# Who adds the residual: VectorE instead of an identity product, in three turns and in half of the last down product

## The chip, the core and the metric

The kernel runs on one core of a Trainium2 chip. The metric is the device time of one execution in microseconds. PE is TensorE, DVE is VectorE, ACT is ScalarE, POOL is GpSimd and SP is SyncE.

## What is computed

One layer over 1024 tokens of 256 channels. A recurrent attention block (token shift, five mixed inputs, projections r, k, v, g, a decay, a linear recurrence over four heads, a group norm, a gate) ends in an output projection; then a residual and a layer norm, a feed-forward block with Hadamard rotations, and again a residual and a layer norm:

```python
out = out * g
attn = einsum('bta,ca->btc', out, W_o)
x = layernorm(x + attn)                        # the first residual
h = silu(x_gate) * x_up                        # x_up, x_gate from the rotated x
ffn = fwht(h * SU_dp) / SCALE @ W_down.T * (Wscale_dp * SCALE)
x = layernorm(x + ffn)                         # the second residual
```

## The kernel before, in words

Tokens are worked in G = 4 turns of 256, numbered g = 0 to 3; J = 2 halves of 128 tokens make a turn. Each engine runs a list of instructions written out by hand, and semaphores join the lists. An engine starts its instructions in the order of its list, so what stands behind a waiting instruction waits too. The feed-forward work runs one turn later, in rounds: round r belongs to the tokens of turn r - 1, so rounds 1 to 3 lie inside turns 1 to 3, and round 4 (r = G) follows turn 3, with no attention work beside it. `first_turn`, `turn(1)` and `late_turn(2)`, `late_turn(3)` hold the order for every engine.

**The first residual.** In turn g, PE transposes the group-normed heads (L1330), ACT scales them (L636), and DVE multiplies by the gate and writes `og` (`gate`, L903). PE then multiplies `og` by `W_o` into PSUM bank 2 (`w_o`, L1342). In turns 0, 2 and 3 `w_o` is called with `add_x=True`: ahead of the wait for `og` PE puts x itself into the bank, as a product of the identity with the tile `xtok` (L1338), and the W_o products add to it. DVE then takes the moments of the sum straight from PSUM (`moments1`, L917, L867, L870), POOL makes the reciprocal root (`rsqrt1`, L441), and DVE writes y (`norm1`, L928). In turn 1 `residual1` is used instead: DVE adds `xtok` to the bank and writes the tile `res` in SBUF (L910), and moments and norm read `res`.

**Behind y.** PE transposes y (`y_transpose`, L1369), ACT takes one half (`y_signed`, L644), DVE makes the butterfly `yu` (L959, L960), and PE rotates it (`rotate_x`, L1375), with which the next round starts. What PE has in its list between `w_o` and `y_transpose` differs by turn. Turn 0: `mix_gate(2)`, `dec1(2)`, `channels(2, "k")`. Turn 2: two down products, `v(3)`, `channels(3, "g")`. Turn 3: five down products of round 2 and four steps of `down(3, 0)`.

**The second residual.** In rounds 1 to 3 DVE adds y to the down product and writes `res2`, which is the same tile as `res` (`residual2`, L985). In round 4 PE does it: `down` is called with `add_y=True` for both halves j, and an identity product with y (L1416) opens each half, ahead of 24 matmuls (L1423). Each half then goes through `moments2`, `rsqrt2` on POOL (L446), `norm2` (L1000) and a store of its own. The down matmuls wait for `hl_ready`, the low part of h, which POOL writes (`h_low`, L459).

A product of two f32 operands is two matmul records in the trace, the products of the `_hi` and `_lo` parts (type fp32r) one each.

Of the kernel before, what the change touches and what calls it, by code (L numbers as in the profile page):

```python
# [32 lines left out]
CH = C // P  # L33
# [99 lines left out]
def build(nc, d):  # L133
    with ExitStack() as ctx:  # L134
# [209 lines left out]
        def y(r):  # L344
            return y_of[:, r % 3]
# [435 lines left out]
        def _(dve):  # L781
# [123 lines left out]
            def residual1(g):  # L905

                dve.wait_ge(wo_psum, g + 1)
                dve.wait_ge(xtok_loaded, 16 * g + 16)
                wait_last(dve, y_ready, g)
                nc.vector.tensor_tensor(res[:], halves(WO_BANK), xtok[:], ALU.add).then_inc(res_ready, 1)  # L910
                dve.wait_ge(res_ready, g)
                moments1(g, res[:])

            def moments1(g, a):
# [65 lines left out]
            def residual2(r):  # L980

                dve.wait_ge(dn_psum, r + 1)
                dve.wait_ge(out_ready, r)
                dve.wait_ge(y_ready, r)
                nc.vector.tensor_tensor(res2[:], halves(DOWN_BANK[r]), y(r), ALU.add).then_inc(res2_ready, 1)  # L985

            def moments2(r, a, added, j0=0, j1=J):
# [16 lines left out]
            def first_turn():  # L1004
                level(0, 0)
                rotate_down(1, 1)
                level(0, 1)
                level(0, 2)
                mix(1, 0)
                level(0, 3)  # L1010
                mix(1, 1)
                level(0, 4)
                mix(1, 2)
                level(0, 5)
                mix(1, 3)
                level(0, 6)
                token_mix(2)
                state(0, 0)
                scale_down(0)
                mix(1, 4)  # L1020
                group_norm(0)
                state(0, 1)
                group_norm_apply(0)
                gate(0)
                mix(2, 0)
                mix(2, 1)
                r_u_k(1)
                moments1(0, halves(WO_BANK))
                mix(2, 2)
                norm1(0, halves(WO_BANK))  # L1030
                mix(2, 3)
                mix(2, 4)
                y_butterfly(1)
# [26 lines left out]
            def late_turn(g):  # L1060

                x_low(g)
                if g == G - 1:
                    moments2(g - 2, res2, res2_ready)
                for n in range(7):
                    it = (None, 0, 1, 2, None, 3, 4)[n]
                    level(g, n, None if it is None else lambda: swiglu(g, it))
                    if g == G - 1 and n == 1:
                        norm2(g - 2, res2)
                swiglu(g, 5)  # L1070
                state(g, 0)
                swiglu(g, 6)
                group_norm(g)
                if g < G - 1:
                    state(g, 1)
                swiglu(g, 7)
                group_norm_apply(g)
                if g < G - 1:
                    r_u_k(g + 1)
                gate(g)  # L1080
                moments1(g, halves(WO_BANK))
                norm1(g, halves(WO_BANK))
                if g == G - 1:
                    residual2(g - 1)
                y_butterfly(g + 1)
                if g < G - 1:
                    residual2(g - 1)
# [24 lines left out]
            for it in range(IT):  # L1112
# [5 lines left out]
                    moments2(G - 1, res2, res2_ready)  # L1118
                elif it == 5:
                    norm2(G - 1, res2)  # L1120
            for j in range(J):

                moments2(G + j, halves(LAST_BANK[j]), dn_psum, j, j + 1)
                norm2(G + j, halves(LAST_BANK[j]), j, j + 1)


        @block.tensor
        def _(pe):
# [202 lines left out]
                                                   norm[:, j, c * P:(c + 1) * P], ident)  # L1331
                last.then_inc(nT_psum, 1)

            def w_o(g, add_x=False):
                if add_x:
                    pe.wait_ge(norm_ready, g + 1)
                    pe.wait_ge(xtok_loaded, 16 * g + 16)
                    nc.tensor.matmul(bank[WO_BANK][:], ident, flat(xtok[:]), start=True, stop=False)  # L1338
                pe.wait_ge(og_ready, g + 1)
                for j in range(J):  # L1340
                    for c in range(CH):
                        last = nc.tensor.matmul(half(WO_BANK, j), og[:, c, j * Q:(j + 1) * Q], proj["o"][:, c],  # L1342
                                                start=c == 0 and not add_x,
                                                stop=c == CH - 1 and (j == J - 1 or not add_x))
                last.then_inc(wo_psum, 1)


# [63 lines left out]
                    last.then_inc(dn_psum, 1)  # L1411

            def down(r, j, first=0, end=IT, b=DOWN_BANK[3], add_y=False):
                if add_y:
                    pe.wait_ge(res2_ready, 3)
                    nc.tensor.matmul(half(b, j), ident, y(r)[:, j], start=True, stop=False)  # L1416
                if r == 3:
                    pe.wait_ge(wd_lo_ready, 4)
                for it in range(first, end):
                    if j == 0:  # L1420
                        pe.wait_ge(hl_ready, IT * r + it + 1)
                    for hp, wp in ((1, 0), (0, 1), (0, 0)):
                        last = nc.tensor.matmul(half(b, j), hs[hp][:, it, j * Q:(j + 1) * Q], wd[wp][:, it],  # L1423
                                                start=it == 0 and hp == 1 and not add_y,
                                                stop=it == IT - 1 and hp == wp == 0)
                if end == IT and (j == J - 1 or add_y):
                    last.then_inc(dn_psum, 1)

            constant = flat(proj["k"][:])
# [1 line left out]
            def first_turn():  # L1431
                keep_warm(2, constant)
                diagonal(0)
                level(0, 0)
                loaded("W_g")
                channels(0, "g", g_psum)
                level(0, 1)
                z(1)
                level(0, 2)
                mix_tiled(1)  # L1440
                level(0, 3)
                pe.wait_ge(A_copied, 3)
                keep_warm(2, constant)
                level(0, 4)
                dec1(1)
                level(0, 5)
                channels(1, "k", k_psum)
                level(0, 6)
                dec2(1)
                k_transpose(0, True)  # L1450
                chunk(0, 0, True)
                rotate_down(0)
                mix_gate(1)
                chunk(0, 1, True)
                v(1)
                z(2)
                norm_transpose(0)
                channels(1, "r", r_psum)
                mix_tiled(2)
                loaded("W_o")  # L1460
                w_o(0, add_x=True)
                mix_gate(2)
                dec1(2)
                channels(2, "k", k_psum)
                y_transpose(1)
                dec2(2)
# [29 lines left out]
            def late_turn(g):  # L1496

                rotate_x(g)
                diagonal(g)
                at = 0  # L1500
                for n in range(7):
                    level(g, n)
                    to = at + (12, 9, 9, 9, 9, 9, 9)[n]
                    while at < to:
                        it, first = divmod(at, 12)
                        end = min(12, first + to - at)
                        up_gate(g, it, first, end)
                        at += end - first
                it, first = divmod(at, 12)
                k_transpose(g, False)  # L1510
                chunk(g, 0, False)
                up_gate(g, it, first)
                up_gate(g, 6)
                down_whole(g - 1, 0, 0, 2)
                chunk(g, 1, False)
                up_gate(g, 7)
                down_whole(g - 1, 0, 2, 7)
                norm_transpose(g)
                if g < G - 1:
                    channels(g + 1, "r", r_psum)  # L1520
                down_whole(g - 1, 0, 7)
                down_whole(g - 1, 1, 0, 3)
                w_o(g, add_x=True)
                if g < G - 1:
                    down_whole(g - 1, 1, 3, 5)
                    v(g + 1)
                    channels(g + 1, "g", g_psum)
                    y_transpose(g + 1)
                    down_whole(g - 1, 1, 5)
                else:  # L1530
                    down_whole(g - 1, 1, 3)
                    down(g, 0, 0, 4)
                    y_transpose(g + 1)
                    down(g, 0, 4)
# [25 lines left out]
            for it in range(IT):  # L1560
                up_gate(G, it)
            for j in range(J):
                down(G, j, b=LAST_BANK[j], add_y=True)


# [61 lines left out]
```

## Time and profile before

| | us |
|---|---|
| median of 3 runs | 230.63 (230.59 to 231.23) |
| the profiled execution | 230.84 |
| its span, first to last instruction | 229.0 |
| PE busy / weight loads / DVE / ACT / POOL | 213.8 / 177.6 / 133.6 / 81.4 / 91.0 |

The times in all rows are those of the profiled execution, counted from the start of its span; what lies outside the span is 1.84 us. In a timeline row the first number is the start, the second the length of one instruction or of a merged run of like ones (its last "x" says how many). Matmuls are pipelined: the recorded length of one has a fixed part that overlaps the next, so what one costs in a row of others is the distance between starts. `odd_pair` is the pair of PSUM banks 1 and 2, so bank 2, with the output projection, carries that name.

### The profile page before, as it was taken

Reading aid. Unit: us, or ns where it says so; the run is one execution under the profiler, and the core shown is the slowest. Engines: PE = TensorE matmul, PEld = TensorE weight load, DVE = VectorE, ACT = ScalarE, POOL = GpSimd, SP = SyncE. Lnnn points to the kernel's source line nnn. Section 1 sums busy time; section 2 is a strip of 40 time slices with the busy share of each in tenths; the row PEclk is TensorE's granted clock in tenths of the full one; section 3 lists DMA queues with packets and bytes.
Section 4 is the critical chain, followed back from the end, with each engine's and each line's share of the span. In section 5 each row is a group of like instructions: output and inputs, shape, how many; then the busy total and the mean of one; then the engine's idle time right before and its main releaser. Section 6 shows DMA issues by size and latency. Waiting matters only on the chain. (4 is left out here: it accounts for less than half of the span.)

```text
span 229.0 us, 4199 instructions
## 1 busy us (share of the span) xinstructions
PE 213.8 (93%) x1564; PEld 177.6 (78%) x1564; DVE 133.6 (58%) x327; ACT 81.4 (36%) x178; POOL 91.0 (40%) x97
## 2 busy tenths in 40 slices
PE   7989999998989999969998999999799999999992
PEld 5658777676667799837788989888688997989991
DVE  2199999865936474575447644534687243445722
ACT  2124775423284024112584342122612533014420
POOL 1064447895871132059103452503226624102541
PEclk9999999999999999995999999999999999999999
DMA  5997000000020000000000000001001000000111
GB/s 147 348 361 305 3 0 4 0 0 4 15 79 0 3 0 4 0 0 0 17 32 0 3 0 3 1 0 47 3 10 38 0 3 0 0 0 12 38 46 46
DMA packets 5859, 9.00 MB, mean 39 GB/s; under 512 B 1424, under 2 KB 4176, under 8 KB 5456
## 3 DMA queue, kind: packets, MB, share of 16 engines
q1 hardware_dynamic: 5296, 8.49, 10.7%
q10 hardware_dynamic: 544, 0.25, 0.5%
q8 instruction: 12, 0.20, 0.3%
q14 instruction: 7, 0.06, 0.1%
HBM read 7.70 MB, written 1.05 MB: 38 GB/s over the span
## 5 line engine op out<-in xcount | busy, mean ns | idle before, releaser
L431 POOL TENSOR_TENSOR kq<-kq,wdec 128x256 f32<-128x256 f32 x28 | 25.5, 910 | 52.0 <-PE even_pair L1280 26.0
L657 ACT ACTIVATE sg<-bank,wsu 128x256 f32<-128x256 f32 x32 | 15.1, 473 | 49.7 <-PE bank L1395 49.7
L827 DVE TENSOR_TENSOR rq<-rq,wdec 128x256 f32<-128x256 f32 x28 | 13.1, 466 | 15.2 <-PE even_pair L1280 7.8
L1395 PE MATMUL bank<-xh_hi,wu_lo 128*128 128x256 f32 x64 | 20.0, 313 | 0.4 <-DVE h L977 0.4
L1395 PE MATMUL bank<-xh_hi,wg_lo 128*128 128x256 f32 x64 | 18.9, 295 | 0.0
L1280 PEld LDWEIGHTS even_pair<-rq,kq 64*128 64x128 f32 x256 | 15.6, 187 | 4.0 <-DVE rq L827 1.5
L1280 PE MATMUL even_pair<-rq,kq 64*128 64x64 f32 x256 | 17.7, 277 | 0.9 <-issue 0.6
L1395 PE MATMUL bank<-xh_lo,wg_hi 128*128 128x256 f32 x64 | 18.1, 282 | 0.0
L1395 PE MATMUL bank<-xh_hi,wu_hi 128*128 128x256 f32 x64 | 18.1, 282 | 0.0
L1395 PE MATMUL bank<-xh_lo,wu_hi 128*128 128x256 f32 x64 | 18.1, 282 | 0.0
L1395 PE MATMUL bank<-xh_hi,wg_hi 128*128 128x256 f32 x64 | 18.0, 282 | 0.0
L801 DVE SCALAR_TENSOR_TENSOR mixed<-bank,vec,xx 128x256 f32<-128x256 f32 x29 | 12.6, 476 | 8.2 <-PE bank L1189 5.6
L459 POOL TENSOR_TENSOR h_lo<-h,h_hi 128x256 fp32r<-128x256 f32 x16 | 11.7, 731 | 11.9 <-ACT h_hi L672 11.8
L1280 PEld LDWEIGHTS odd_pair<-rq,kq 64*128 64x128 f32 x192 | 11.8, 187 | 5.2 <-issue 3.0
L1280 PE MATMUL odd_pair<-rq,kq 64*128 64x64 f32 x192 | 13.3, 277 | 2.1 <-POOL kq L431 1.2
L977 DVE SCALAR_TENSOR_TENSOR h<-bank,wsu,sg 128x256 f32<-128x256 f32 x16 | 7.7, 481 | 11.3 <-ACT sg L657 11.2
L1395 PEld LDWEIGHTS bank<-xh_hi,wu_lo 128*128 128x128 f32 x64 | 12.1, 190 | 1.6 <-DVE h L977 0.6
L843 DVE COPY_PREDICATED A<-const,even_pair 128x256 f32<-128x256 uint32 x24 | 11.3, 538 | 3.3 <-ACT A L606 3.3
L436 POOL TENSOR_TENSOR grs<-gvar,neghalf 128x8 f32<-128x8 f32 x4 | 6.6, 1642 | 16.7 <-DVE gvar L891 16.6
L1395 PEld LDWEIGHTS bank<-xh_hi,wg_lo 128*128 128x128 f32 x64 | 12.2, 191 | 0.4
L1395 PEld LDWEIGHTS bank<-xh_lo,wg_hi 128*128 128x128 f32 x64 | 12.2, 191 | 0.0
L1395 PEld LDWEIGHTS bank<-xh_hi,wg_hi 128*128 128x128 f32 x64 | 12.2, 191 | 0.0
(173 smaller groups left out, 531.8 us busy)
## 6 DMA issues: line engine op xcount, KB each, us to landing
wdownT<-wdown_dram SPq DMA_DIRECT2D x1, 1024.0 KB, 7.4
wup<-wup_dram SPq DMA_DIRECT2D x1, 1024.0 KB, 10.2
wgate<-wgate_dram SPq DMA_DIRECT2D x1, 1024.0 KB, 11.9
xtok<-xtok_dram SPq DMA_DIRECT2D x4, 256.0 KB, 3.2
xT<-xT_dram SPq DMA_DIRECT2D x3, 257.0 KB, 3.8
out_dram<-wdownT SPq DMA_DIRECT2D x3, 256.0 KB, 2.2
const<-const_dram SPq DMA_DIRECT2D x1, 417.0 KB, 7.9
xT<-xT_dram SPq DMA_DIRECT2D x1, 256.0 KB, 3.6
```

The lines of the kernel that those rows point to most:

```text
L431: nc.gpsimd.tensor_tensor(kk, kk, ww, ALU.mult).then_inc(k_scaled, 1)
L436: nc.gpsimd.tensor_tensor(grs[:], gvar[:], neghalf[:], ALU.pow).then_inc(grs_ready, 1)
L459: nc.gpsimd.tensor_tensor(hs[1][:, it], h[:, it % HB], hs[0][:, it].bitcast(F32), ALU.subtract).then_inc(hl_ready, 1)
L657: nc.scalar.activation(sg[:, it % 2], half(UG_BANK[it % 2], 1), ACT.Silu, scale=wsu[:, IT + it:IT + it + 1]).then_inc(silu_ready, 1)
L801: last = nc.vector.scalar_tensor_tensor(mixed[:, i % 2, c], half(*mix_place(g, MIXES[i], c)), vcol("maa_" + MIXES[i], c), xx[:, g % 2, c], ...
L827: nc.vector.tensor_tensor(qq, qq, ww, ALU.mult).then_inc(q_scaled, 1)
L843: last = nc.vector.copy_predicated(A[:, e].rearrange("p a (b h l) -> p a b h l", h=2, l=Ln)[:, :, :, 1], masks[:, m0:m0 + HALF].bitcast(U3 ...
L977: nc.vector.scalar_tensor_tensor(to, half(UG_BANK[it % 2], 0), wsu[:, it:it + 1], sg[:, it % 2], ALU.mult, ALU.mult).then_inc(h_ready, 1)
L1280: last = nc.tensor.matmul(of_level(n)[:, e, a * HALF:(a + 1) * HALF].rearrange("p (b l) -> p b l", l=Ln), kq[lo:hi, g % 2, c, j * Q:(j + 1 ...
L1395: last = nc.tensor.matmul(half(b, e), (wu, wg)[e][wp][:, c, it * P:(it + 1) * P], xh[xp][:, c], start=n % 6 == 0, stop=n % 6 == 5)
```

## The change

`residual1` replaces `moments1` straight from PSUM in turns 0, 2 and 3, so that all turns do it as turn 1 does: `w_o` loses its identity product and its waits for `norm_ready` and `xtok_loaded`, and moments and norm read `res` in SBUF. In round 4, half j = 0 has no identity product; DVE adds y to that half into `res2[:, 0]`, and its moments and norm read this. Half j = 1 stays as it was. Two waits of VectorE on its own earlier work are raised, since `res` and `res2` are one tile.

```diff
 def residual1(g):
-    dve.wait_ge(res_ready, g)
+    dve.wait_ge(res_ready, g + 1)
     moments1(g, res[:])
 def residual2(r):
-    dve.wait_ge(y_ready, r)
+    dve.wait_ge(y_ready, min(r + 2, G))
     nc.vector.tensor_tensor(res2[:], halves(DOWN_BANK[r]), y(r), ALU.add).then_inc(res2_ready, 1)
 def first_turn():                               # DVE, turn 0
     r_u_k(1)
-    moments1(0, halves(WO_BANK))
+    residual1(0)
     mix(2, 2)
-    norm1(0, halves(WO_BANK))
+    norm1(0, res[:])
 def late_turn(g):                               # DVE, turns 2 and 3
     gate(g)
-    moments1(g, halves(WO_BANK))
-    norm1(g, halves(WO_BANK))
+    residual1(g)
+    norm1(g, res[:])
...
-for j in range(J):
-    moments2(G + j, halves(LAST_BANK[j]), dn_psum, j, j + 1)
-    norm2(G + j, halves(LAST_BANK[j]), j, j + 1)
+dve.wait_ge(dn_psum, G + 1)
+dve.wait_ge(out_ready, G)
+nc.vector.tensor_tensor(res2[:, 0], half(LAST_BANK[0], 0), y(G)[:, 0], ALU.add).then_inc(res2_ready, 1)
+moments2(G, res2, res2_ready, 0, 1)
+norm2(G, res2, 0, 1)
+moments2(G + 1, halves(LAST_BANK[1]), dn_psum, 1, J)
+norm2(G + 1, halves(LAST_BANK[1]), 1, J)
...
-def w_o(g, add_x=False):
-    if add_x:
-        pe.wait_ge(norm_ready, g + 1)
-        pe.wait_ge(xtok_loaded, 16 * g + 16)
-        nc.tensor.matmul(bank[WO_BANK][:], ident, flat(xtok[:]), start=True, stop=False)
+def w_o(g):
     pe.wait_ge(og_ready, g + 1)
...
 def down(r, j, first=0, end=IT, b=DOWN_BANK[3], add_y=False):
+    if r == G:
+        pe.wait_ge(res2_ready, 3)
     if add_y:
-        pe.wait_ge(res2_ready, 3)
         nc.tensor.matmul(half(b, j), ident, y(r)[:, j], start=True, stop=False)
...
 for j in range(J):
-    down(G, j, b=LAST_BANK[j], add_y=True)
+    down(G, j, b=LAST_BANK[j], add_y=j == 1)
```

## Rows read from the trace of the kernel before

**Rows 1.** The page's part 1: busy us (share of the span) xinstructions of each engine.
```profile
PE 213.8 (93%) x1564; PEld 177.6 (78%) x1564; DVE 133.6 (58%) x327; ACT 81.4 (36%) x178; POOL 91.0 (40%) x97
```

**Rows 2.** The chain that ended last, in time: start us, us, what.
```profile
211.96 6.02 PE bank L1395 x48
...
221.31 0.44 DVE stat L990
```

**Rows 3.** Groups by line and shape: busy us, mean ns | idle before, releaser.
```profile
L1338 PE MATMUL odd_pair<-xtok,const 128*128 128x512 f32 x6 | 3.2, 610 | 0.0
...
L928 DVE TENSOR_SCALAR y<-odd_pair,m_mean_var,rs 128x256 f32<-128x256 f32 x6 | 3.0, 539 | 1.7 <-POOL rs L441 1.6
...
L928 DVE TENSOR_SCALAR y<-res,m_mean_var,rs 128x256 f32<-128x256 f32 x2 | 0.7, 410 | 0.8 <-POOL rs L441 0.8
L910 DVE TENSOR_TENSOR res<-odd_pair,xtok 128x512 f32<-128x512 f32 x1 | 0.7, 692 | 2.6 <-PE odd_pair L1342 2.6
```

**Rows 4.** Timeline of turn 0: start us, us, engine line op, [idle before <-releaser].
```profile
55.56 1.12 PE L1338 MATMUL odd_pair<-xtok,const 128*128 128x512 f32 x2
...
56.52 1.89 PE L1342 MATMUL odd_pair<-W_o,og 128*128 128x256 f32 x8
...
57.23 0.87 DVE L810 SCALAR_TENSOR_TENSOR ruk<-even_pair,vec,kq 128x256 f32<-128x256 f32 x2
...
58.45 0.76 DVE L917 BATCH_NORM_STATS2 stat<-odd_pair 128x6 f32<-128x256 f32 x2 [0.36 <-PE odd_pair L1342]
...
60.53 0.99 DVE L928 TENSOR_SCALAR y<-odd_pair,m_mean_var,rs 128x256 f32<-128x256 f32 x2
...
61.58 0.45 PEld L1369 LDWEIGHTS even_pair<-const,y 128*128 128x128 f32 x4
...
63.93 1.13 PE L1375 MATMUL odd_pair<-yu,const 128*128 128x512 f32 x2 [1.03 <-DVE yu L960]
...
67.00 1.08 POOL L431 TENSOR_TENSOR kq<-kq,wdec 128x256 f32<-128x256 f32 x1 [0.80 <-PE even_pair L1280]
```

**Rows 5.** Timeline of turn 2, around its output projection.
```profile
152.20 1.59 PEld L1342 LDWEIGHTS odd_pair<-W_o,og 128*128 128x128 f32 x8 [0.57 <-DVE og L903]
...
156.29 0.99 DVE L928 TENSOR_SCALAR y<-odd_pair,m_mean_var,rs 128x256 f32<-128x256 f32 x2 [0.81 <-POOL rs L441]
...
158.14 0.57 PEld L1369 LDWEIGHTS even_pair<-const,y 128*128 128x128 f32 x4
```

**Rows 6.** Timeline of turn 3, around its output projection.
```profile
193.04 0.69 DVE L903 TENSOR_TENSOR og<-nT,gT 128x512 f32<-128x512 f32 x1 [1.80 <-ACT nT L636]
...
193.52 1.02 PE L1338 MATMUL odd_pair<-xtok,const 128*128 128x512 f32 x2
...
194.38 1.89 PE L1342 MATMUL odd_pair<-W_o,og 128*128 128x256 f32 x8
...
196.30 0.77 DVE L917 BATCH_NORM_STATS2 stat<-odd_pair 128x6 f32<-128x256 f32 x2 [2.57 <-PE odd_pair L1342]
...
198.37 0.99 DVE L928 TENSOR_SCALAR y<-odd_pair,m_mean_var,rs 128x256 f32<-128x256 f32 x2 [0.81 <-POOL rs L441]
...
199.59 0.46 PEld L1369 LDWEIGHTS even_pair<-const,y 128*128 128x128 f32 x4
```

**Rows 7.** Timeline of the end.
```profile
217.81 0.59 PE L1416 MATMUL bank<-y,const 128*128 128x256 f32 x2
...
218.86 1.44 POOL L459 TENSOR_TENSOR h_lo<-h,h_hi 128x256 fp32r<-128x256 f32 x2 [0.71 <-ACT h_hi L672]
...
220.64 0.19 PEld L1423 LDWEIGHTS bank<-wd_hi,h_lo 128*128 128x128 f32 x1
```

**Rows 8.** Stretches: length; PE, PEld, DVE, ACT, POOL busy (count); granted clock, DMA share, GB/s.
```profile
60.00:64.00 4.00, 2.97 (x18) 2.10 (x16) 3.83 (x10) 2.34 (x6) 3.93 (x5) 1.00 0.18 54
98.70:102.70 4.00, 1.73 (x20) 1.25 (x20) 2.44 (x7) 0.65 (x2) 2.06 (x2) 0.96 0.00 0
102.70:109.40 6.70, 6.70 (x19) 4.77 (x18) 3.37 (x8) 1.40 (x3) 5.59 (x5) 0.52 0.00 0
```

More of the change, by code:

```diff
@@ L1342, in w_o @@
                         last = nc.tensor.matmul(half(WO_BANK, j), og[:, c, j * Q:(j + 1) * Q], proj["o"][:, c],
-                                                start=c == 0 and not add_x,
-                                                stop=c == CH - 1 and (j == J - 1 or not add_x))
+                                                start=c == 0, stop=c == CH - 1)
                 last.then_inc(wo_psum, 1)
@@ L1425, in down @@
                                                 stop=it == IT - 1 and hp == wp == 0)
-                if end == IT and (j == J - 1 or add_y):
+                if end == IT and (j == J - 1 or r == G):
                     last.then_inc(dn_psum, 1)
@@ L1460, in first_turn @@
                 loaded("W_o")
-                w_o(0, add_x=True)
+                w_o(0)
                 mix_gate(2)
@@ L1522, in late_turn @@
                 down_whole(g - 1, 1, 0, 3)
-                w_o(g, add_x=True)
+                w_o(g)
                 if g < G - 1:
```

## The prediction

> **What bounds the kernel now.** I read the page's busy shares first: PE is busy for 213.8 us of a span of 229.0, 93%, and DVE for 58% [rows 1]. The chain that ended last is, over its last 15 us, PE's run of matmuls and then DVE's moments [rows 2]. So the kernel is bound by PE, but a program of hand-ordered lists is bound by PE only where PE does not wait. The change takes matmuls out at four places; what each is worth is read from the timeline there, by one question: when PE comes earlier, is its next operand there? That is why the rest of the reading is of timelines [rows 4 to 7]. Last I looked for the granted clock, since one stretch of 6.7 us ran at 0.52 of full speed [rows 8].
>
> **What is removed and added.** PE loses three 512-wide identity products of two records each. In turn 3 such a pair is followed by the next matmul after 194.38 - 193.52 = 0.86 us [rows 6], in turn 0 after 56.52 - 55.56 = 0.96 us [rows 4]. It also loses one 256-wide identity product, half of 0.86, so 0.43 us. Together 0.96 + 2 x 0.86 + 0.43 = 3.11 us of PE. DVE gains three 512-wide adds of 0.692 us and, in exchange, its norms read SBUF: 410 ns for one instead of 539 [rows 3], and two of them in a turn, so 0.25 us back by the means (0.26). The moments cost the same from either source. With 0.03 us for DVE to see its own result, y comes 0.69 + 0.03 - 0.25 = 0.47 us later than the end of the projection did, in each of the three turns.
>
> **Turn 0: +0.08 us.** Without the identity the projection ends 0.96 us earlier. DVE can't use that: it waited only 0.36 us for it, and is busy with `ruk` until 57.23 + 0.87 = 58.10 [rows 4]. The new add starts there (as early as 58.02, since neighbours overlap by 0.08), and the moments at 58.74 to 58.82 instead of 58.45, 0.29 to 0.37 later. The faster norms give 0.25 back, so y is 0.04 to 0.12 later. Before, y ended at 60.53 + 0.99 = 61.52 and PE's transposition began at 61.58: PE was just in time, so y now sets it, and the 0.96 us that PE won turn into waiting. Behind it stands `rotate_x`, for which PE already waited 1.03 us on `yu` [rows 4]; DVE reaches `yu` through an unbroken row of mixes, so it moves with y. I take +0.08.
>
> **Turn 2: 0.** The weights of the W_o product were loaded at 152.20, after 0.57 us of waiting for `og` [rows 5]. The identity product filled just that wait, so its removal brings nothing: between -0.1 and +0.1, for the overlap of a weight load (about 0.19 us here [rows 7]) with the matmul before it. Then y is late by 0.47 us: 156.29 + 0.99 + 0.47 = 157.75. PE transposes it at 158.14, after `v` and `channels` [rows 5], so 0.39 us of cover is left. If the cover were gone, the excess would be added one to one.
>
> **Turn 3: -0.12 us.** `og` is there at 193.04 + 0.69 = 193.73; the first W_o matmul was at 194.38, behind the identity [rows 6]. It can start at 193.79 (0.06 for the semaphore, as y to its transposition in turn 0) to 193.98 (with a weight load laid bare), so 0.40 to 0.59 us earlier. y ended at 199.36; now 199.36 - 0.59 + 0.47 = 199.24 to 199.43, and its transposition can begin at 199.30 to 199.49. It was at 199.59, set by PE's queue [rows 6]; PE now comes at 199.00 to 199.19 and waits. Gain 0.10 to 0.29, less up to 0.1 for the weight load that is no longer loaded ahead. I take 0.12. All behind it (`ya`, `yu`, the rotation, round 4) moves with it.
>
> **The end: -0.29 us.** Without its identity product (from 217.81) the first half's 24 matmuls come 0.43 us earlier [rows 7]. The load for the last step stood at 220.64 and would be at 220.21; but it needs the last `h_lo`, which POOL ends at 218.86 + 1.44 = 220.30, seen at 220.35 [rows 7]. So 0.14 us come back, and 0.29 remain; -0.43 if `h_lo` isn't late, -0.1 if the wait also bares a load. The second half and its tail follow PE unchanged. The first half's own tail gains an add between 0.35 us (half of the 512-wide one) and 0.69 us [rows 3]. It is hidden: that tail began at 221.31 [rows 2] and the second half needs DVE only some 3 us later (220.64 - 217.81 = 2.8 us is what the identity and seven of eight steps of a half take [rows 7]).
>
> **Covers.** On POOL `rsqrt1` waits up to 0.7 us longer. In turn 0 mixes and weight splits stand behind it, and after them POOL still waited 0.80 us for PE at 67.00 [rows 4]; in turn 2 it holds the last split of the down weights, used in turn 3; in turn 3 the `h_low` work of round 4. On SP each load of `xtok` waits for y and is used a turn later. On ACT only `y_signed` depends on y. The raised wait on `res_ready` is what turn 1 does already. The raised one on `y_ready` makes `residual2(2)` wait for the end of the norm ahead of it in turn 3, under 0.1 us, while `yu` behind it waits for ACT. I count both as nothing.
>
> **Sum.** +0.08 + 0 - 0.12 - 0.29 = -0.33 us. The profiled execution would take 230.84 - 0.33 = 230.51 us. The median of the runs is 0.21 us under that execution, so the forecast is 230.3. With the bounds of all four (+0.12 + 0.1 + 0 - 0.1 = +0.12; +0.04 - 0.1 - 0.29 - 0.43 = -0.78) this case alone reaches from 229.9 to 230.8.
>
> The rows show the norm from SBUF 0.13 us shorter than from PSUM [rows 3]. The Trainium skill (VectorE: DVE Perf Modes, the section on the TRN2 errata) has 120 + FD cycles from PSUM and 58 + FD/2 from SBUF, at 0.96 GHz and FD = 256 an estimate of 0.39 and 0.19 us, so 0.40 us back for a pair; by it turns 0 and 3 would each end 0.15 us earlier and the sum would be -0.63. The trace agrees with the direction, and its 0.410 us beside 0.539 us stand against the size.
>
> **The rivals.**
> A: PE's work is saved in full. It would take y never to be late. Then 3.11 us go: 230.63 - 3.11 = 227.5. Against it are the waits named above, 0.57 us on `og` in turn 2 and y just in time in turn 0. For it is only the busy share. A milder form has turn 0 at zero, turn 3 at -0.4 and the end at -0.43: 229.7, faster by just over the bound. The Trainium skill (Perfetto Trace Analysis, Identifying Performance Opportunities) states the rule behind A, that a kernel generally gains by relieving its most contended engine. 3% for A, 17% for the milder form.
> B, slower: DVE's 0.47 us lie on the path in all three turns. That is so from the point at which PE reaches y's transposition before y, with the projection not ended any earlier for DVE. Then 3 x 0.47 - 0.29 = +1.1, 231.7. Turn 0 is nearly such a place (but the 0.36 us wait of DVE is won), turn 2 has 0.39 us of cover and turn 3 an earlier start. 6%.
> C, slower: the clock falls once more. Before the slow stretch PE was busy for 1.73 us of 4, then it ran for 6.7 us at about half speed, at a cost of 6.7 x (1 - 0.52) = 3.2 us [rows 8]. Turn 0 is the nearest other place: 2.97 us of 4 [rows 8], and the change leaves some 0.3 us more of idle time there. If that made the clock fall: 230.3 + 3.2 = 233.5. The distance from 2.97 to 1.73 speaks against it. 5%. The Trainium skill (TensorE: Matmul & The Clock Gate, Part 1) says that idleness puts the array back to half clock, a rule that speaks against taking filler work from PE.
> D: the slow stretch of turn 1 shrinks or goes, since all that leads to it is shifted by a tenth of a microsecond: 227.0 to 229.5. Nothing in the rows favours it. 6%.
> E: the change adds no work and loses none on the path, the same within 0.1 us: 230.6. It is inside the forecast.
>
> **How the numbers follow.** Forecast with E 63%, A and its milder form 20%, B 6%, C 5%, D 6%. A measurement of this kernel can tell about 0.3%, 0.7 us, from no change: faster is below 229.94, slower above 231.32. Faster: A's 20%, D's 6% and 4% from the low edge of the forecast, 0.30. Slower: B, C and 1% of the forecast, 0.12. Same: 0.58. The range leaves out C, D's larger part and the full A, some 12%, and is cut at 229.3, 0.4 us under the milder A, and at 231.3, short of B.
>
> **What would show each step.** Right: the moments of turn 0 begin about 0.3 us later than at 58.45, and PE waits ahead of its transposition; in turn 2 the W_o product starts at the end of `og` and nothing behind it moves; in turn 3 PE waits for y for some 0.2 us; at the end a small wait on `h_lo` before the first half's last step. Wrong: PE's transposition of y in any turn earlier by more than 0.3 us than the turn's start is; a second stretch with the clock at half; a wait on y in turn 2.

## The result, and the profile after

The changed kernel took 233.96 us (233.76 to 235.47, four runs) beside 230.93 us (230.59 to 232.17, four runs) of the kernel before; the ratio is 1.0182, with a 95% interval of 1.0121 to 1.0244. It is slower by 1.8%, where I had forecast 230.3 us and no measurable change. The profiled execution took 233.96 us with a span of 232.2.

The page of the changed kernel, its span, part 1 (busy time) and the clock line of part 2 (granted clock in tenths, 40 slices of 5.8 us):

```profile
span 232.2 us, 4193 instructions
...
PE 213.5 (92%) x1556; PEld 176.9 (76%) x1556; DVE 138.8 (60%) x331; ACT 81.7 (35%) x178; POOL 90.6 (39%) x97
...
PEclk9999999999988999995899999999999999999999
```

The clock line of the kernel before:

```profile
PEclk9999999999999999995999999999999999999999
```

PE's busy time is 0.3 us lower than before, and not 3.11 us, since more of its work ran at the lower clock, and the span is 3.2 us longer. The slices show one more fall of the clock, in slices 12 and 13, ahead of the one in turn 1 that both have. DVE is busy for 5.2 us more, far above the 2.5 us or so that three 0.69 us adds and one 0.42 us add amount to.

To find the places I cut the execution at DVE instructions that all kernels have: the gate of each turn (L903), the first instruction of each following round (`x_low`, L969), and the last norm (L1000). The timelines of DVE, kernel before (its gate of turn 3 stands in [rows 6], at 193.04):

```profile
53.92 0.69 DVE L903 TENSOR_TENSOR og<-nT,gT 128x512 f32<-128x512 f32 x1 [1.80 <-ACT nT L636]
...
65.83 0.76 DVE L969 SCALAR_TENSOR_TENSOR xh_lo<-odd_pair,xh_hi 128x256 fp32r<-128x256 f32 x2 [1.96 <-ACT xh_hi L652]
...
104.12 0.69 DVE L903 TENSOR_TENSOR og<-nT,gT 128x512 f32<-128x512 f32 x1 [0.33 <-ACT nT L636]
...
119.29 0.76 DVE L969 SCALAR_TENSOR_TENSOR xh_lo<-odd_pair,xh_hi 128x256 fp32r<-128x256 f32 x2 [1.91 <-ACT xh_hi L652]
...
151.45 0.69 DVE L903 TENSOR_TENSOR og<-nT,gT 128x512 f32<-128x512 f32 x1
...
162.33 0.76 DVE L969 SCALAR_TENSOR_TENSOR xh_lo<-odd_pair,xh_hi 128x256 fp32r<-128x256 f32 x2 [1.31 <-ACT xh_hi L652]
...
203.62 0.76 DVE L969 SCALAR_TENSOR_TENSOR xh_lo<-odd_pair,xh_hi 128x256 fp32r<-128x256 f32 x2 [1.91 <-ACT xh_hi L652]
...
226.34 0.54 DVE L1000 TENSOR_SCALAR wdownT<-odd_pair,m_mean_var,rs 128x256 f32<-128x256 f32 x1 [0.81 <-POOL rs L446]
```

And of the changed kernel:

```profile
53.88 0.69 DVE L903 TENSOR_TENSOR og<-nT,gT 128x512 f32<-128x512 f32 x1 [1.80 <-ACT nT L636]
...
67.61 0.76 DVE L969 SCALAR_TENSOR_TENSOR xh_lo<-odd_pair,xh_hi 128x256 fp32r<-128x256 f32 x2 [1.96 <-ACT xh_hi L652]
...
107.70 1.65 DVE L903 TENSOR_TENSOR og<-nT,gT 128x512 f32<-128x512 f32 x1 [0.53 <-ACT nT L636]
...
122.64 0.76 DVE L969 SCALAR_TENSOR_TENSOR xh_lo<-odd_pair,xh_hi 128x256 fp32r<-128x256 f32 x2 [1.91 <-ACT xh_hi L652]
...
154.82 0.69 DVE L903 TENSOR_TENSOR og<-nT,gT 128x512 f32<-128x512 f32 x1
...
166.09 0.76 DVE L969 SCALAR_TENSOR_TENSOR xh_lo<-odd_pair,xh_hi 128x256 fp32r<-128x256 f32 x2 [1.30 <-ACT xh_hi L652]
...
196.73 0.69 DVE L903 TENSOR_TENSOR og<-nT,gT 128x512 f32<-128x512 f32 x1 [1.80 <-ACT nT L636]
...
207.06 0.76 DVE L969 SCALAR_TENSOR_TENSOR xh_lo<-odd_pair,xh_hi 128x256 fp32r<-128x256 f32 x2 [1.91 <-ACT xh_hi L652]
...
229.47 0.54 DVE L1000 TENSOR_SCALAR wdownT<-odd_pair,m_mean_var,rs 128x256 f32<-128x256 f32 x1 [0.81 <-POOL rs L446]
```

The differences, in us:

| stretch | before | after | change | forecast |
|---|---|---|---|---|
| start, to the gate of turn 0 | 53.92 | 53.88 | -0.04 | 0 |
| turn 0: its gate to x_low of round 1 | 11.91 | 13.73 | +1.82 | +0.08 |
| to the gate of turn 1 | 38.29 | 40.09 | +1.80 | 0 |
| turn 1: to x_low of round 2 | 15.17 | 14.94 | -0.23 | 0 |
| to the gate of turn 2 | 32.16 | 32.18 | +0.02 | 0 |
| turn 2: to x_low of round 3 | 10.88 | 11.27 | +0.39 | 0 |
| to the gate of turn 3 | 30.71 | 30.64 | -0.07 | 0 |
| turn 3: to x_low of round 4 | 10.58 | 10.33 | -0.25 | -0.12 |
| round 4 and the tail | 22.72 | 22.41 | -0.31 | -0.29 |

So there are three losses, of 1.82, 1.80 and 0.39 us; the -0.23 us of turn 1 belongs to the second, as shown below. The first is seen in the timeline of the changed kernel's turn 0:

```profile
57.97 0.68 DVE L910 TENSOR_TENSOR res<-odd_pair,xtok 128x512 f32<-128x512 f32 x1
...
60.75 2.54 DVE L928 TENSOR_SCALAR y<-res,m_mean_var,rs 128x256 f32<-128x256 f32 x2
60.79 1.08 POOL L418 TENSOR_TENSOR x_r<-mixed,xT 128x512 f32<-128x512 f32 x1
...
61.83 1.31 POOL L453 TENSOR_TENSOR wg_lo<-wgate,wg_hi 128x512 fp32r<-128x512 f32 x1
...
63.35 0.66 PE L1367 MATMUL even_pair<-const,y 128*128 128x128 f32 x4 [1.66 <-DVE y L928]
...
65.70 1.12 PE L1373 MATMUL odd_pair<-yu,const 128*128 128x512 f32 x2 [1.06 <-DVE yu L960]
```

The add stands where I put it, at 57.97, and the norms begin at 60.75. But the pair takes 2.54 us, not 0.74. It ends at 63.29, 0.15 us behind two instructions of POOL, which run from 60.79 to 63.14 without a break. PE waits 1.66 us for y, and the rotation is 1.77 us later than in [rows 4].

Turn 2 has the same thing once:

```profile
160.31 1.26 POOL L453 TENSOR_TENSOR wd_lo<-wdown,wd_hi 128x512 fp32r<-128x512 f32 x1
160.37 1.67 DVE L928 TENSOR_SCALAR y<-res,m_mean_var,rs 128x256 f32<-128x256 f32 x2 [0.81 <-POOL rs L441]
...
162.10 0.65 PE L1367 MATMUL even_pair<-const,y 128*128 128x128 f32 x4 [0.23 <-DVE y L928]
```

POOL's split of the down weights runs from 160.31 to 161.57, and the pair takes 1.67 us. The cover of 0.39 us that I had counted is used up, and PE waits for y: its transposition is 0.59 us later behind the gate than before (162.10 - 154.82 against 158.14 - 151.45), of which 0.39 us reach x_low. In turn 3 POOL has nothing to do behind its reciprocal root, and the pair takes 0.73 us:

```profile
201.55 0.69 POOL L441 TENSOR_TENSOR rs<-m_var,neghalf 128x2 f32<-128x2 f32 x1 [6.43 <-DVE m_var L870]
...
202.28 0.73 DVE L928 TENSOR_SCALAR y<-res,m_mean_var,rs 128x256 f32<-128x256 f32 x2 [0.81 <-POOL rs L441]
```

The 1.80 us between turns 0 and 1 are the clock's. Stretches of the changed kernel (columns as in [rows 8]): the one with the wait for y, the one that follows, and the fall in turn 1:

```profile
61.40:65.40 4.00, 1.58 (x10) 0.72 (x8) 4.00 (x8) 1.74 (x4) 2.99 (x4) 1.00 0.16 44
67.60:71.30 3.70, 3.70 (x22) 3.22 (x22) 2.10 (x5) 3.54 (x10) 1.08 (x1) 0.54 0.00 0
105.80:112.00 6.20, 6.20 (x18) 4.24 (x17) 4.52 (x9) 1.40 (x3) 4.67 (x5) 0.50 0.01 3
```

PE was busy for 1.58 us of 4, and then ran 3.7 us at 0.54 of full speed, near the lower of its two levels (1.2 GHz, full speed being 2.4). In the kernel before, the clock was full there in the profiled execution. What the falls cost can be read from the profiles without any (e9 and e10 below): there the stretch to the gate of turn 1 takes 38.02 us and turn 1 takes 12.75 us, in the kernel before and in the changed one alike. So the falls cost 0.27 + 2.42 = 2.69 us in the kernel before and 2.07 + 2.19 = 4.26 us in the changed one, 1.57 us more; the other 1.6 us of the difference are work on the path.

Executions of one and the same kernel differ in where and for how long the clock falls, and eight are left out of the counts as disturbed: four of the kernel before at 241 to 243 us (granted clock 0.93 to 0.94) and four of e12, which has fillers, at 238 to 241 us (0.94 to 0.95).

### The profile page after: what moved, and what is told of

The parts are those of the page before. It is cut to its first block and busy times, and to the rows that moved or that the text cites. A ratio compares the mean times of both kernels' runs of the same rounds, so it can differ in the third digit from the quotient of the medians.

```text
span 232.2 us, 4193 instructions
## 1 busy us (share of the span) xinstructions
PE 213.5 (92%) x1556; PEld 176.9 (76%) x1556; DVE 138.8 (60%) x331; ACT 81.7 (35%) x178; POOL 90.6 (39%) x97
## 5 line engine op out<-in xcount | busy, mean ns | idle before, releaser
L1283 PEld LDWEIGHTS even_pair<-rq,kq 64*128 64x128 f32 x256 | 16.1, 192 | 4.0 <-DVE rq L827 1.5
L1283 PE MATMUL even_pair<-rq,kq 64*128 64x64 f32 x256 | 18.3, 283 | 0.9 <-issue 0.6
```

Source lines behind the costliest of these rows:

```text
L1283: last = nc.tensor.matmul(of_level(n)[:, e, a * HALF:(a + 1) * HALF].rearrange("p (b l) -> p b l", l=Ln), kq[lo:hi, g % 2, c, j * Q:(j + 1 ...
```

## The experiments

There are two theories of the norms. **P**, the port: the norm of y from SBUF is held up while POOL works. **L**, the longer chain: DVE's added work ahead of y makes it late. And there are three of the clock: it falls because PE waits (a consequence of P), or **F**, because the identity product is missing as filler, or by chance. Fillers are matmuls of a constant whose result nobody reads (`keep_warm`). e1 to e4 and e9 to e12 ran on one chip, e5 to e8 on another, each with runs of the kernel before beside them.

**e1: the sum stays in PSUM.**

```diff
 def residual1(g):
-    nc.vector.tensor_tensor(res[:], halves(WO_BANK), xtok[:], ALU.add).then_inc(res_ready, 1)
+    a = res[:] if g == 1 else halves(WO_BANK)
+    nc.vector.tensor_tensor(a, halves(WO_BANK), xtok[:], ALU.add).then_inc(res_ready, 1)
...
-    moments1(g, res[:])
+    moments1(g, a)
...
-                norm1(0, res[:])
+                norm1(0, halves(WO_BANK))
...
-                norm1(g, res[:])
+                norm1(g, halves(WO_BANK))
```

> The changed kernel, except that in turns 0, 2 and 3 residual1 writes the sum back into the PSUM bank (not into res), and moments and norm read it there. PE's and DVE's work stay those of the change, only the norm no longer reads SBUF. Theory P (port): the norm of y from SBUF is held up while POOL works, 2.54 us for a pair in turn 0 and 1.67 in turn 2 instead of 0.74; from PSUM it isn't, so a pair takes 0.99 us everywhere, y of turn 0 ends at about 61.8, the clock does not fall in turn 0, and the time is 230.4 to 230.9, as before or 0.3 us under it. Rival L (longer chain): the slowdown comes from DVE's added work ahead of y; it is still there, so the time stays at 233.5 to 234.5. Rival F (filler): PE misses the identity product as filler and the clock falls for that; here too it is missing, so the clock falls in turn 0 and the time is 232.5 or more.

Measured: 228.05 and 227.91 us at a granted clock of 0.995 to 0.996, 232.49 and 232.44 us at 0.977. The group of norms from PSUM:

```profile
L929 DVE TENSOR_SCALAR y<-odd_pair,m_mean_var,rs 128x256 f32<-128x256 f32 x6 | 3.0, 539 | 1.7 <-POOL rs L441 1.6
```

It is 539 ns in the mean, as before, with all of DVE's added work in place; turn 0 is 12.19 us, 0.28 above the kernel before. L is refuted: the added work costs 0.28 us, not 1.82. Two of four runs show a granted clock of 0.977 although nothing holds y up in this version, so the median (230.24 us) says little, and neither pair of runs is at the 230.4 to 230.9 us that I had expected.

**e2: POOL waits for y.**

```diff
     rsqrt1(0)
+    pool.wait_ge(y_ready, 1)
     mix_add(2, 2)
...
     rsqrt1(g)
+    pool.wait_ge(y_ready, g + 1)
     split_low(wd, wdown, wd_hi_ready, 4, wd_lo_ready, 3)
```

> The changed kernel, except that POOL waits for y before it goes on behind rsqrt1 in turn 0 (x_r) and in turn 2 (last split of the down weights). DVE and PE do exactly what they do in the changed kernel. Theory P: the pairs of norms take 0.74 us in all turns, y of turn 0 ends at 61.5, no fall of the clock in turn 0; POOL's x_r starts 0.7 us later, which its slack covers; 230.2 to 230.9. Rivals L and F: nothing on DVE or PE is changed, so 233.5 to 234.5 (or more, since POOL is later).

Measured: 232.50 us (231.18 to 233.93), granted clocks of 0.970 to 0.985. All eight norms from SBUF, in the grouped view:

```profile
L930 DVE TENSOR_SCALAR y<-res,m_mean_var,rs 128x256 f32<-128x256 f32 x8 | 2.9, 411 | 2.5 <-POOL rs L441 2.4
```

411 ns in the mean, instead of 752 ns in the changed kernel, with not one instruction of DVE or PE changed. This shows P. The time itself missed my expectation for two reasons. POOL's `x_r` starts late and a mix of DVE waits for it, for which I had counted on slack; the stretch of turn 0 is 12.49 us, 0.58 above the kernel before:

```profile
61.67 1.09 POOL L418 TENSOR_TENSOR x_r<-mixed,xT 128x512 f32<-128x512 f32 x1 [0.85 <-DVE y L930]
...
62.86 0.48 DVE L803 SCALAR_TENSOR_TENSOR mixed<-bank,vec,xx 128x256 f32<-128x256 f32 x1 [0.48 <-POOL x_r L418]
```

And the clock fell between turns 0 and 1 in the profiled run (39.87 us to the gate of turn 1, against 38.02 without a fall) although y was not held up.

**e3: filler ahead of y's transposition in turn 0.**

```diff
+    keep_warm(4, constant)
     y_transpose(1)
     dec2(2)
```

> The changed kernel with four extra 256-wide matmuls of a constant on PE ahead of the transposition of y in turn 0 (about 1.7 us of PE work, into a bank that is free). The norms stay held up. Theory P with the clock as its consequence: y of turn 0 ends at 63.3 as in the changed kernel, PE's wait of 1.66 us is filled, the granted clock stays full between 67 and 72, and the 1.6 us that the slow stretch cost come back: 232.2 to 232.6. If the clock is independent of that wait, it falls all the same and the time stays at 234.0.

Measured: 229.65, 229.79, 230.73 and 234.10 us, at granted clocks of 1.000, 0.999, 0.990 and 0.977. PE's timeline and two stretches of the profiled run:

```profile
61.46 1.89 PE L1138 MATMUL even_pair<-W_k 128*128 128x256 f32 x8
63.29 0.66 PE L1367 MATMUL even_pair<-const,y 128*128 128x128 f32 x4
```

```profile
61.40:65.40 4.00, 3.18 (x18) 2.08 (x16) 4.00 (x8) 1.80 (x4) 2.99 (x4) 1.00 0.15 53
67.60:71.30 3.70, 3.70 (x32) 3.42 (x33) 2.10 (x5) 3.59 (x10) 1.08 (x1) 1.00 0.00 0
```

The norms are held up as before (y ends at 63.23), PE's wait is full of matmuls, and PE reaches the transposition just as y comes. PE is busy for 3.18 us of 4, and the clock stays at its full level. The stretch up to the gate of turn 1 is 38.01 us instead of 40.09. The profiled run came out 2.5 us better than expected, because the fall in turn 1 went too; the run at 0.977 shows that the filler does not exclude a fall.

**e4: the end alone**, on the kernel before:

```diff
+nc.vector.tensor_tensor(res2[:, 0], half(LAST_BANK[0], 0), y(G)[:, 0], ALU.add).then_inc(res2_ready, 1)
+moments2(G, res2, res2_ready, 0, 1)
+norm2(G, res2, 0, 1)
...
-    down(G, j, b=LAST_BANK[j], add_y=True)
+    down(G, j, b=LAST_BANK[j], add_y=j == 1)
```

> The kernel before with only the end changed: y of the first half of round 4 is added by DVE. My forecast for this part was -0.29 us (bounds -0.10 and -0.43): 230.3 to 230.5, with the first half's last step waiting 0.1 us for the low part of h. In the changed kernel the distance from the last up_gate matmul to the last half's moments shrank, which agrees. If the part costs time, over 230.8.

Measured: 233.10 us (230.91 to 234.80), granted clocks of 0.962 to 0.985. The expected 230.3 to 230.5 us were missed, and the time is useless for a part of 0.3 us: three of four runs were at 0.977 or less, with turn 0 untouched, and the profiled run's gate of turn 0 came 1.8 us later than before. The stretch that the edit touches, round 4 and the tail, is 22.41 us instead of 22.72. The profiled run has the second fall too, between turns 0 and 1, although PE ahead of it was exactly as busy as in the kernel before ([rows 8], 2.97 us of 4):

```profile
61.80:65.80 4.00, 2.97 (x18) 2.09 (x16) 3.82 (x10) 2.36 (x6) 3.93 (x5) 1.00 0.19 56
68.00:72.00 4.00, 4.00 (x21) 3.36 (x19) 2.35 (x6) 3.65 (x9) 1.08 (x1) 0.57 0.00 0
```

A median over four runs can't show parts of this size. e5 to e8 therefore have more runs each, and e9 to e12 fill PE's waits so that the clock stays up.

**e5: turn 3 and the end only**, turns 0 and 2 as before:

```diff
-    w_o(g, add_x=True)
+    w_o(g, add_x=g < G - 1)
...
+    if g == G - 1:
+        residual1(g)
+        norm1(g, res[:])
+        residual2(g - 1)
+    else:
+        moments1(g, halves(WO_BANK))
+        norm1(g, halves(WO_BANK))
```

> The kernel before with DVE's addition in turn 3 and in the first half of the end only; turns 0 and 2 keep the identity product. Both places are ones where POOL leaves DVE alone in the traces of the changed kernel (norm pair 0.73 us in turn 3). Theory P: the stretch from turn 3's gate to round 4's x_low shortens by 0.25 us and the end by 0.31 us, so 0.56 us less than before on equal clock, 230.1 against 230.7; no norm is held up. Rival L (any DVE addition ahead of y costs): turn 3 gets longer by 0.2 to 0.5 us.

Measured: 230.08 us (227.18 to 232.36, 12 runs) beside 230.92 us (228.03 to 234.68, 22 runs) of the kernel before; the ratio is 0.9974 (0.9911 to 1.0037), not told from no change by itself. Among runs of like granted clock it shows: seven of e5 at 0.985 have a median of 230.21 us, eight of the kernel before at 0.983 to 0.985, on the same chip, 230.76 us. Turn 3 is 10.33 us, the end 22.42. The pair of norms in turn 3 takes 0.73 us. The stretches are as expected.

**e6: e5 with fillers where PE waits**, in turn 0 behind y and in turn 1:

```diff
     y_transpose(1)
     dec2(2)
+    keep_warm(2, constant, XH_BANK)
...
     z(g + 2)
     mix_tiled(g + 2)
+    keep_warm(3, constant)
     norm_transpose(g)
```

> The kernel of e5 with filler matmuls of a constant where PE waits: two (0.86 us) ahead of rotate_x of round 1, where it waited 1.03 us, and three (1.3 us) ahead of the transposition of the group norm in turn 1, where it waited 1.55 us. If the falls of the clock follow PE's waits there, none of its runs shows a granted clock under 0.99 and the time is 227.5 to 228.3 in all of them. If the falls have another cause, the clock is under 0.99 in half of the runs, as in the kernel before, and the median is 230.

Measured: 227.47 us (227.24 to 227.75, 11 runs), ratio to the kernel before 0.9902 (0.9868 to 0.9937). No run was below a granted clock of 0.994, as expected, and the times are up to 0.3 us under the 227.5 to 228.3 us that I had expected. Its stretches, the same as in [rows 8]:

```profile
60.00:64.00 4.00, 4.00 (x21) 2.78 (x21) 3.71 (x9) 2.46 (x6) 3.93 (x5) 1.00 0.21 71
98.70:102.70 4.00, 3.36 (x28) 2.33 (x30) 2.45 (x6) 0.56 (x3) 2.04 (x2) 1.00 0.00 0
102.70:109.40 6.70, 6.36 (x30) 4.53 (x31) 5.26 (x14) 2.34 (x5) 6.07 (x5) 1.00 0.01 2
```

PE is busy for 4.00 us where it was for 2.97, and for 3.36 where it was for 1.73, and the clock is full in all three. This version is faster than the kernel before by 1.0%, and than the changed one (e7, the same chip) by 3%.

**e7: the changed kernel again.**

> The changed kernel again, beside the others on one chip, to see how often its clock falls. Theory P with the clock as its consequence: y in turn 0 is held up in every run, PE's wait of 1.66 us more makes the clock fall between turns 0 and 1 in nearly every run (granted clock 0.97 to 0.98), and the median is 233.5 to 234.5. If the falls come and go by chance alone, half of its runs are at 0.985 or above, and the median is 231.5 to 232.5.

Measured: 234.53 us (229.70 to 235.63, six runs): one at a granted clock of 0.999, five at 0.969 to 0.978. The profiled run is one of the latter, and its stretch from the gate of turn 0 to the gate of turn 1 is 14.68 + 41.60 = 56.28 us, against 53.82 in the first profile, and its turn 1 takes 12.75 us, as without a fall. So this run has one long fall where the first profile has two, at nearly the same granted clock (0.978 and 0.977): the mean clock doesn't say how often it fell.

**e8: DVE's addition in turn 0 only**, on the kernel before:

```diff
     r_u_k(1)
-    moments1(0, halves(WO_BANK))
+    residual1(0)
     mix(2, 2)
-    norm1(0, halves(WO_BANK))
+    norm1(0, res[:])
...
-    w_o(0, add_x=True)
+    w_o(0)
```

> The kernel before with DVE's addition in turn 0 only. Theory P: the pair of norms of turn 0 takes 2.5 us and y is 1.8 us later than before (9.41 us behind the gate of turn 0, not 7.60); nothing else differs, so at equal clock 1.8 us more than before, and with one more fall of the clock 3.4: 232.5 to 234.1. Rival L: y is only 0.3 us later; 230.9 to 231.2.

Measured: 234.40 us (232.84 to 235.97, six runs), ratio 1.0210 (1.0127 to 1.0293). One run at 0.985, five at 0.968 to 0.977. The edit of turn 0 alone gives a time like that of the whole change, 0.3 us above the range that I had expected of P, and far above L's 231.2. Its norms, which bring y 9.41 us behind the gate, as P had it:

```profile
60.70 2.54 DVE L928 TENSOR_SCALAR y<-res,m_mean_var,rs 128x256 f32<-128x256 f32 x2
```

**e9 to e12: the kernels with fillers.** e9 is the kernel before, e10 the changed kernel (with those of e3 too), e11 is e2, e12 is e1, each with the fillers of e6; for e10:

```diff
+    keep_warm(4, constant)
     y_transpose(1)
     dec2(2)
+    keep_warm(2, constant, XH_BANK)
...
+    keep_warm(3, constant)
     norm_transpose(g)
```

> The kernel before with the fillers of e6 (two ahead of rotate_x of round 1, three ahead of the transposition of the group norm in turn 1) and nothing else. If PE's waits make the clock fall, all runs are at 0.994 or above and 228.0 to 228.4, as its own runs without a fall were (228.03 to 228.52); the difference to e6 is then the 0.56 us of turn 3 and the end. If not, half of the runs are at 230.5 or more.

> The changed kernel with these fillers and the four of e3 ahead of the transposition of y in turn 0, so that the clock stays full and the held-up norms alone are measured. Theory P, from the segments: turn 0 +1.82, turn 2 +0.39, turn 3 -0.25, end -0.31, together +1.65 us against e9: 229.7 to 230.0 in all runs. If the whole slowdown were the clock's, it would be under e9.

> e2 (POOL waits for y in turns 0 and 2) with the fillers of e6. The norms aren't held up; in turn 0 POOL's wait delays x_r and so one mix of DVE by 0.57 us. Segments against e9: +0.58, 0, -0.25, -0.31: e9 + 0.0, so 228.0 to 228.4. If the longer chain on DVE were the cause, it would be at 229.5 or more.

> e1 (the sum stays in PSUM in turns 0, 2 and 3) with the fillers of e6. Segments against e9: turn 0 +0.29, turn 2 0, turn 3 +0.03, end -0.31: e9 + 0.0, so 228.0 to 228.4. This prices DVE's addition itself, with no norm from SBUF: if it costs what the changed kernel lost, 229.5 or more.

Measured, in ten runs each (e6 in eleven, on the other chip), with the stretches of the profiled execution (granted clock 0.997 to 1.000), and the sum from the gate of turn 0 to the last norm:

| kernel | median us (range) | turn 0 | turn 2 | turn 3 | end | gate of turn 0 to last norm |
|---|---|---|---|---|---|---|
| e9, before | 228.86 (227.91 to 231.29) | 11.91 | 10.88 | 10.58 | 22.72 | 169.72 |
| e10, changed | 229.69 (229.40 to 230.51) | 13.73 | 11.27 | 10.34 | 22.43 | 171.40 |
| e11, POOL waits | 228.23 (227.93 to 230.21) | 12.50 | 10.87 | 10.33 | 22.42 | 169.73 |
| e12, sum in PSUM | 228.21 (228.11 to 228.51), six undisturbed | 12.19 | 10.88 | 10.60 | 22.43 | 169.72 |
| e6, turn 3 and end | 227.47 (227.24 to 227.75) | 11.92 | 10.87 | 10.34 | 22.41 | 169.14 |

Of the 36 undisturbed runs of e9 to e12 only one (e9, 231.29 us) had a granted clock below 0.994, and of e6's 11 none. With the clock held, the stretches add up to a few hundredths: e10 is e9 + 1.68 us, where P expected 1.65, e11 and e12 are e9 + 0.01 and 0.00, e6 is e9 - 0.58. So the held-up norms are worth 1.7 us by themselves, and taking the hold-up away, in either of two ways, takes the whole loss away. The medians are less sharp. e9 was expected at 228.0 to 228.4 us in all runs and had one there and one just under, at 227.91 us; at a full clock eight of its runs lie at 227.91 to 229.16 us and one at 231.00, and no trace shows where that time goes. e10 has the median that I had expected, but single runs from 229.40 to 230.51 us; e11 and e12 have theirs inside the expected 228.0 to 228.4 us. The medians of e9 and e10 are 0.83 us apart, their fastest runs 1.49 us.

## Why the prediction was wrong

**The step that failed** is the exchange in "What is removed and added": "its norms read SBUF: 410 ns for one instead of 539", so 0.25 us back, "in each of the three turns". The 410 ns came from the only norms of y that read SBUF, those of turn 1, and there POOL was idle. I carried it over to turns 0 and 2 without asking what POOL does in the 0.74 us of a pair. In both turns it begins, at the moment at which it releases the norm, its next instruction in SBUF. The runs showed 2.54 us and 1.67 us in place of 0.74. The row was not wrong, it was of another situation. Two of the signs that I had named for being wrong came: a wait on y in turn 2, and a second stretch with the clock at about half.

The trace of the kernel before had the other situation too. `norm2` of rounds 1 to 3 is the same operation, reads `res` and writes SBUF (into `outs`, which lies in the tile `wdownT`). Its six instructions took 608 ns in the mean, not 410, and in the timeline a pair that starts 0.06 us behind an instruction of POOL takes 1.15 us, the first of the two 0.82:

```profile
L1000 DVE TENSOR_SCALAR wdownT<-res,m_mean_var,rs 128x256 f32<-128x256 f32 x6 | 3.4, 608 | 0.0
```

```profile
209.52 0.74 POOL L459 TENSOR_TENSOR h_lo<-h,h_hi 128x256 fp32r<-128x256 f32 x1 [3.23 <-ACT h_hi L672]
209.58 1.15 DVE L1000 TENSOR_SCALAR wdownT<-res,m_mean_var,rs 128x256 f32<-128x256 f32 x2
```

So the step could have been priced from rows: the same form at two durations is a question to ask before either is carried over.

The traces show the mechanism in these numbers: a norm from SBUF takes 0.41 us alone; beside an instruction of POOL (1.08 to 1.31 us) it takes 1.27 to 1.35 us and ends about 0.15 us behind it; a norm from PSUM takes 0.54 us beside the same POOL instructions, in e1. The Trainium skill (SBUF — State Buffer, Who interferes with whom) states the rule: VectorE shares one pair of SBUF ports with GpSimd, a `tensor_scalar` from SBUF to SBUF can run in a mode that takes it, the pair is locked for a whole instruction, and the other engine waits. The traces agree with it in the numbers above. It is the mode whose speed I had cited in the prediction; I stopped at the speed.

**Turn 0** was forecast at +0.08 and was +1.82. Of my working, the start of DVE's add (57.97, forecast 58.02 to 58.10) and the later moments (58.69, forecast 58.74 to 58.82) held. e2 gives the time from the gate to the end of y with the hold-up taken away: 7.61 us, against 7.60 before, so the forecast of y would have been high by less than 0.1.

**Turn 2** was forecast at 0 and was +0.39. With the hold-up away (e11) or the sum in PSUM (e12) it is 10.87 and 10.88 us, against 10.88. That "the excess would be added one to one" beyond the cover did not hold in full: PE's transposition was 0.59 us later, x_low 0.39 us, so 0.20 us were made up between the two.

**Turn 3** was -0.25 against -0.12, inside the bounds of 0 to 0.29: the W_o product starts at 197.47, 0.05 us behind the end of `og`, so the earliest start of the forecast came true and no weight load was laid bare. **The end** was -0.31 against -0.29, and the mechanism is in the trace of the changed kernel: weight loads come 0.12 us apart, but the last step of the first half stands at 0.25, a wait for the low part of h, which POOL ends at 223.73, of 0.13 us (forecast 0.14); then DVE's add:

```profile
222.30 1.43 POOL L459 TENSOR_TENSOR h_lo<-h,h_hi 128x256 fp32r<-128x256 f32 x2 [0.70 <-ACT h_hi L672]
...
223.54 0.19 PEld L1422 LDWEIGHTS bank<-wd_hi,h_hi 128*128 128x128 f32 x1
...
223.79 0.19 PEld L1422 LDWEIGHTS bank<-wd_hi,h_lo 128*128 128x128 f32 x1
...
224.45 0.42 DVE L1123 TENSOR_TENSOR res<-bank,y 128x256 f32<-128x256 f32 x1 [2.00 <-PE bank L1422]
```

**Rival B**, the longer chain of DVE (theory L), was 0.28 us in turn 0 without the faster norms (e1) and was covered in turn 2. The time was above B's 231.7 us, but not by B's mechanism. **Rival A** fell too: 3.11 us of PE's work went and at a held clock nothing came of it but the 0.56 to 0.58 us of turn 3 and the end (e6 against e9). The sum of its milder form is 230.63 - 0.4 - 0.43 = 229.8, not 229.7.

**Rival C**, the clock, was given 5%, and it came: a second fall, ahead of turn 1. My price was 3.2 us, for a fall like the one in turn 1; both falls together cost 1.57 us more than the one of the kernel before. I named the place, turn 0, but argued from 0.3 us more of idle time; with the held-up norms PE was busy for 1.58 us of 4, where the kernel before had 2.97.

How far the clock is a consequence can be read from counts. Of 56 undisturbed runs of the kernel before beside e1 to e12, 16 had a granted clock of 0.994 or more, 20 of about 0.984 and 20 of 0.977 or less, with median times of 228.3, 230.8 and 232.4 us. Of the changed kernel's ten runs nine were at 0.978 or less, of e8's six five. With the waits filled one of 47 was below 0.994, or five of 51 with the four disturbed ones of e12. So filling PE's waits keeps the clock up in nearly all runs, which e6 and e9 to e12 show; and the kernels with held-up norms are at 0.978 or less in 14 of 16 runs, the kernel before in 20 of 56. That the held-up norms cause a given fall is not shown: e4, with an untouched turn 0, and e2, without the hold-up, had three of four runs at 0.978 or less, and e5, with the same turn 0 as e4, one of twelve. Theory F, that the missing identity is what makes the clock fall, has nothing for it (e1, without identity, had a low clock in two of four runs, e4, with it in turns 0, 2 and 3, in three of four) but wasn't excluded for small effects. What decides in which executions of one kernel the clock falls stays open.

So the 3.0 us between the medians are about 1.7 us of work on the path, net, and for the rest the clock.

## What to carry to other kernels

A duration holds for the neighbours it was measured beside. Before an operand of VectorE is moved from PSUM to SBUF, look at what GpSimd does at the place where it is going to run, above all behind an instruction of GpSimd that releases it: there both start at once. And look through the trace for the same operation beside a busy GpSimd: here it stood in the kernel before, at twice the duration. Where the clock falls now and then, count what a loss on the path may bring with it: here 1.7 us of it came with 1.6 us of clock in the profiled execution. Matmuls of a constant in PE's waits were free here (turn 0 of e9 is 11.91 us, as before) and worth 1.1% (e6 against e5), more than the 0.56 us that the good half of the change brings.

## What was not expected of the hardware

The hold-up works in the other direction and for another kind of instruction. The gate (L903) multiplies two tiles of SBUF. In turn 1 of the kernel before it started at 104.12 and took 0.69 us, and POOL's `x_r`, started 0.03 us later, took 1.80 us, not 1.27:

```profile
104.15 1.80 POOL L418 TENSOR_TENSOR x_r<-mixed,xT 128x512 f32<-128x512 f32 x1
```

In the changed kernel `x_r` started first, and the gate behind it took 1.65 us (the row at 107.70 above):

```profile
107.53 1.27 POOL L418 TENSOR_TENSOR x_r<-mixed,xT 128x512 f32<-128x512 f32 x1
```

In these two rows the one that started first kept its usual time and the other waited, with starts 0.03 us apart in the first case. In turn 0, where the norm is recorded at 60.75 and POOL's `x_r` at 60.79, it was POOL, the later one by the record, that kept its 1.08 us. The gate costs the comparison nothing: at a full clock it takes 0.88 us in e9 and in e10.

And the clock shows in the times as levels: on each of the two chips undisturbed runs of the kernel before lie at 228.0 to 228.7, 230.3 to 231.0 and 232.1 to 232.7 us, with nothing between and three at 234.4 to 234.7, so a median over a few runs of such a kernel says what the clock did and not what an edit did. Stretches between fixed instructions repeat better: to the gate of turn 1 it was 38.01 to 38.03 us in all eight profiles without a fall there.
